# Two bidirectional WKV layers in a fused kernel: the division by Ln and Exp on ScalarE, and ScalarE's own Silu

**Profiler page.** The page is one execution under the profiler, slowest core; times in us unless marked ns, Lnnn a source line. Parts: engine busy times, 40 slices in busy tenths (PEclk is TensorE's granted clock), DMA queues, the critical chain, the costliest instruction groups (busy, mean ns, idle before and its releaser), DMA issues. The chain is left out here.

```text
span 1118.3 us, 15391 instructions
## 1 busy us (share of the span) xinstructions
PE 799.5 (71%) x3948; PEld 610.0 (55%) x3949; DVE 917.1 (82%) x971; ACT 525.4 (47%) x858; POOL 452.7 (40%) x352
## 2 busy tenths in 40 slices
PE   1018859778999589949849769889834667678765
PEld 1017637557676477849749658778722333333332
DVE  6999994986831189989989979999926999999885
ACT  3335533323211344543534525454314888888884
POOL 3863313413257442453271554464044444552210
PEclk9999879889999899978969869999956799998998
DMA  3327662320034835544553555564157344431111
GB/s 119 99 78 240 231 216 76 132 85 1 20 123 170 281 118 173 192 130 165 185 157 134 176 169 166 169 211 157 39 191 185 74 97 103 104 91 42 38 38 38
DMA packets 66217, 145.81 MB, mean 130 GB/s; under 512 B 7731, under 2 KB 7731, under 8 KB 65907
## 3 DMA queue, kind: packets, MB, share of 16 engines
q1 hardware_dynamic: 56438, 120.02, 32.2%
q0 software_dynamic: 9728, 25.17, 8.8%
HBM read 103.75 MB, written 41.42 MB: 130 GB/s over the span
## 5 line engine op out<-in xcount | busy, mean ns | idle before, releaser
L1081 PE MATMUL ps<-wuh,ah 128*128 x376 | 138.1, 367 | 68.6 <-POOL wul L844 65.0
L844 POOL TENSOR_TENSOR wul<-rawu,wuh 128x704 f32 (+1 forms) x64 | 117.1, 1859 | 124.0 <-ACT wuh L887 124.0
L1081 PE MATMUL ps<-wul,ah 128*128 x376 | 131.2, 349 | 0.0
L1081 PE MATMUL ps<-wuh,al 128*128 x376 | 131.0, 348 | 0.0
L1081 PEld LDWEIGHTS ps<-wuh,ah 128*128 128x128 f32 x376 | 79.5, 211 | 78.8 <-issue 78.6
L848 POOL TENSOR_TENSOR wdl<-rawd,wdh 128x512 f32 (+3 forms) x48 | 68.5, 1454 | 95.1 <-ACT wdh L895 95.1
L1411 PE MATMUL ps_i<-wq,xqT 128*128 128x512 bf16 x256 | 76.1, 464 | 35.8 <-DVE pre L1358 34.7
L917 ACT ACTIVATE gatev<-ps 128x352 f32<-128x352 f32 x47 | 21.6, 460 | 130.5 <-DVE piece L1008 59.3
L1081 PEld LDWEIGHTS ps<-wul,ah 128*128 128x128 f32 x376 | 79.6, 212 | 0.1
L648 PE MATMUL ps_u<-xh,s13h 128*128 128x512 f32 (+1 forms) x192 | 79.6, 415 | 0.0
L1081 PEld LDWEIGHTS ps<-wuh,al 128*128 128x128 f32 x376 | 79.4, 211 | 0.0
(11 more groups left out here) (214 smaller groups left out, 2400.6 us busy)
## 6 DMA issues: line engine op xcount, KB each, us to landing
rawu<-w SPq DMA_DIRECT2D x64, 352.0 KB, 4.1
rows_in<-xslots SPq DMA_DIRECT2D x47, 256.0 KB, 3.5
yslots<-y_sb SPq DMA_DIRECT2D x47, 256.0 KB, 2.4
xslots<-zero SPq DMA_DIRECT2D x9, 1280.0 KB, 6.9
k_in<-kT SPq DMA_DIRECT2D x32, 256.0 KB, 3.0
raw<-wp SPq DMA_DIRECT2D x16, 512.0 KB, 4.7
rawd<-w SPq DMA_DIRECT2D x32, 256.0 KB, 4.4
piece<-wp SPq DMA_DIRECT2D x16, 512.0 KB, 5.2
```

Source lines behind the costliest of these rows:

```text
L844: pool.tensor_tensor(buffer(wul, n, j), rawu[:, j], f32(buffer(wuh, n, j)), ALU.subtract).then_inc(s["pool_lo"], 1)
L1081: last = pe.matmul(ps[:, p, 0:F], l_[:, p, c], r_, start=(c == 0 and k == 0), stop=(c == CK - 1 and k == 2))
```

**Starting point.**

| What | Value |
|---|---|
| time, median of 3 runs | 1123.96 us (1123.3 to 1126.18) |
| the profiled execution: its own time, its span | 1120.05 us, 1118.3 us |
| busy over the span: PE, DVE, ACT, POOL | 799.5, 917.1, 525.4, 452.7 us |
| DVE busy in 62 to 325 us (rest of the first stage) | 215.24 of 263 us; PE 201.95, granted clock 0.91 |
| DVE busy in 372 to 840 us (experts and layer-1 mixer) | 403.00 of 468 us; PE 358.56, granted clock 0.87; ACT 196.71 |
| DVE busy in 700 to 800 us | 98.67 of 100 us |
| the reciprocal in the expert stage (L1031), 16 times | 3343 ns each |
| writes of `ratio` in the expert stage (L987) | 12 at a mean of 1873 ns, 4 at a mean of 743 ns, same shape |

**Reference program.**

```
def wkv(r, k, v, w, u, time_emb):            # called with r = x, k = v = the side input
    tf = sigmoid(sum(time_emb, -1))
    decay = exp(-exp(w)) * (0.5 + 0.5 * tf)
    ek = exp(min(k, 30)); ekv = ek * v
    nf, df = forward scans  (a = a * decay + ekv_t,  b = b * decay + ek_t)
    nb, db = the same scans, reversed in time
    euk = exp(min(u + k, 30))
    num = nf + nb - ekv + euk * v
    den = df + db - ek + euk
    return sigmoid(r) * (num / max(den, 1e-8)) * (0.8 + 0.2 * tf)

layer 0:  h = wkv(x, ...);  x1 = x + sum over the top 2 of 16 experts of weight * swiglu_e(h) + swiglu_shared(h)
          swiglu(t) = (silu(t @ w1.T) * (t @ w3.T)) @ w2.T      # expert width 352, shared width 704
layer 1:  h = wkv(x1, ...); x2 = x1 + bitlinear(layer_norm(gelu(silu(bitlinear(h)))))   # inner width 2048
```

**Patch.** In both mixers `1/den` is no longer VectorE's reciprocal. ScalarE takes `Ln` and then `Exp` with scale -1 of the denominator, and VectorE applies one Newton step that is folded into the products: `(den*inv - 2) * (num * -k * inv)`. In the first stage the sigmoid of `r` is `0.5 * (1 + tanh(r/2))`, the factor 0.5 being folded into `half_out`, where before it was `1 + exp(-r)` inside the denominator. The VectorE part of a unit is cut in three: `scan_dve`, `sum_dve` and `divide_dve`, and `divide_dve(u)` comes behind `scan_dve(u + 1)`. `fw` is doubled for that. Both feed-forward gates use ScalarE's `Silu` instead of `Tanh` and an extra product on VectorE. In the expert stage the two backward scans, the sum and the rounding of the weight pieces move to other parts of the block triple, ScalarE no longer waits for the rounding in front of the gate, and the ternary copy and the load of a piece come one part later.

```diff
-                dve.tensor_scalar(ofac[:], tf[:], 0.2, 0.8, ALU.mult, ALU.add).then_inc(s["tf"], 1)
+                dve.tensor_scalar(ofac[:], tf[:], -0.2, -0.8, ALU.mult, ALU.add).then_inc(s["tf"], 1)
+                dve.tensor_scalar(half_out[:], tf[:], -0.1, -0.4, ALU.mult, ALU.add).then_inc(s["tf"], 1)
...
             def prep_dve(dve, u):
                 p = u % 2
                 dve.wait_ge(s[f"k_in{p}"], landed(u))
-                dve.tensor_scalar(ev[:, p, 1], k_in[:, p], 30.0, None, ALU.min).then_inc(s["k_clipped"], 1)
+                wait(dve, s["mixed_ready"], u - 1)
+                dve.tensor_scalar(ev[:, p, 1], k_in[:, p], 30.0, None, ALU.min).then_inc(s["clipped"], 1)
                 dve.tensor_scalar(uv[:, p, 1], k_in[:, p], wu_sb[:, 1, u % CK:u % CK + 1], 30.0,
-                                  ALU.add, ALU.min).then_inc(s["uk_clipped"], 1)
+                                  ALU.add, ALU.min).then_inc(s["clipped"], 1)
 
             def prep_act(act, u):
                 p = u % 2
-                act.wait_ge(s["k_clipped"], u + 1)
+                act.wait_ge(s[f"x_in{p}"], landed(u))
+                act.activation(x_in[:, p], x_in[:, p], ACT.Tanh, scale=0.5).then_inc(s["gate"], 1)
+                act.wait_ge(s["clipped"], 2 * u + 1)
                 act.activation(ev[:, p, 1], ev[:, p, 1], ACT.Exp).then_inc(s["ek_ready"], 1)
-                act.wait_ge(s["uk_clipped"], u + 1)
+                act.wait_ge(s["clipped"], 2 * u + 2)
                 act.activation(uv[:, p, 1], uv[:, p, 1], ACT.Exp).then_inc(s["eu_ready"], 1)
-                act.wait_ge(s[f"x_in{p}"], landed(u))
-                act.activation(x_in[:, p], x_in[:, p], ACT.Exp, scale=-1.0).then_inc(s["ex"], 1)
-                act.wait_ge(s["ex"], 2 * u + 1)
-                act.activation(x_in[:, p], x_in[:, p], ACT.Copy, bias=1.0).then_inc(s["ex"], 1)
+
+            def invert_act(act, u):
+
+                p = u % 2
+                act.wait_ge(s["step"], 3 * u + 3)
+                act.activation(ev[:, p, 1], fw[:, p, 1], ACT.Ln).then_inc(s["inv"], 1)
+                act.wait_ge(s["inv"], 2 * u + 1)
+                act.activation(ev[:, p, 1], ev[:, p, 1], ACT.Exp, scale=-1.0).then_inc(s["inv"], 1)
 
             def prep_pool(pool, u):
                 p = u % 2
...
                 pool.wait_ge(s["eu_ready"], u + 1)
                 pool.tensor_tensor(uv[:, p, 0], uv[:, p, 1], k_in[:, p], ALU.mult).then_inc(s["uv_ready"], 1)
 
-            def mix_dve(dve, u):
-                b, c, p = u // CK, u % CK, u % 2
-                d = decay[:, 0, b, c:c + 1]
+            def scan_dve(dve, u):
+                p = u % 2
                 held = ps_d[:, u:u + 1].to_broadcast([P, T])
-                steps = 8
                 dve.wait_ge(s["ev_ready"], u + 1)
-                wait(dve, s["mixed_ready"], u)
+                wait(dve, s["mixed_ready"], u - 1)
+                wait(dve, s["step"], 3 * u - 2)
                 for j in range(2):
-                    dve.tensor_tensor_scan(fw[:, j], held, ev[:, p, j], 0.0,
-                                           ALU.mult, ALU.add).then_inc(s["step"], 1)
+                    dve.tensor_tensor_scan(fw[:, p, j], held, ev[:, p, j], 0.0,
+                                           ALU.mult, ALU.add).then_inc(s["scan"], 1)
                 for j in range(2):
                     dve.tensor_tensor_scan(bw[:, j, ::-1], held, ev[:, p, j, ::-1], 0.0,
-                                           ALU.mult, ALU.add).then_inc(s["step"], 1)
-                dve.wait_ge(s["step"], steps * u + 4)
-
-                dve.scalar_tensor_tensor(out=fw[:, :, 0:T - 1], in0=bw[:, :, 1:T], scalar=d, in1=fw[:, :, 0:T - 1],
-                                         op0=ALU.mult, op1=ALU.add).then_inc(s["step"], 1)
+                                           ALU.mult, ALU.add).then_inc(s["scan"], 1)
+
+            def sum_dve(dve, u):
+                b, c, p = u // CK, u % CK, u % 2
+                dve.wait_ge(s["scan"], 4 * u + 4)
+
+                dve.scalar_tensor_tensor(out=fw[:, p, :, 0:T - 1], in0=bw[:, :, 1:T], scalar=decay[:, 0, b, c:c + 1],
+                                         in1=fw[:, p, :, 0:T - 1], op0=ALU.mult, op1=ALU.add).then_inc(s["step"], 1)
                 dve.wait_ge(s["uv_ready"], u + 1)
-                dve.wait_ge(s["step"], steps * u + 5)
-                dve.tensor_tensor(fw[:], fw[:], uv[:, p], ALU.add).then_inc(s["step"], 1)
-                dve.wait_ge(s["step"], steps * u + 6)
-
-                dve.wait_ge(s["ex"], 2 * u + 2)
-                dve.scalar_tensor_tensor(out=fw[:, 1], in0=fw[:, 1], scalar=1e-8, in1=x_in[:, p],
-                                         op0=ALU.max, op1=ALU.mult).then_inc(s["step"], 1)
-                dve.wait_ge(s["step"], steps * u + 7)
-                dve.reciprocal(fw[:, 1], fw[:, 1]).then_inc(s["step"], 1)
-                dve.wait_ge(s["step"], steps * u + 8)
+                dve.wait_ge(s["step"], 3 * u + 1)
+                dve.tensor_tensor(fw[:, p], fw[:, p], uv[:, p], ALU.add).then_inc(s["step"], 1)
+                dve.wait_ge(s["step"], 3 * u + 2)
+                dve.tensor_scalar(fw[:, p, 1], fw[:, p, 1], 1e-8, None, ALU.max).then_inc(s["step"], 1)
+
+            def divide_dve(dve, u):
+
+                b, p = u // CK, u % 2
+                dve.wait_ge(s["inv"], 2 * u + 2)
+                dve.tensor_tensor(uv[:, p, 1], fw[:, p, 1], ev[:, p, 1], ALU.mult).then_inc(s["newton"], 1)
+                dve.scalar_tensor_tensor(out=fw[:, p, 0], in0=fw[:, p, 0], scalar=half_out[:, b:b + 1], in1=ev[:, p, 1],
+                                         op0=ALU.mult, op1=ALU.mult).then_inc(s["newton"], 1)
+                dve.wait_ge(s["newton"], 3 * u + 2)
+                dve.scalar_tensor_tensor(out=fw[:, p, 0], in0=uv[:, p, 1], scalar=-2.0, in1=fw[:, p, 0],
+                                         op0=ALU.add, op1=ALU.mult).then_inc(s["newton"], 1)
+                dve.wait_ge(s["gate"], u + 1)
                 wait(dve, s["mixed_read"], u - 1)
                 wait(dve, s["x_lo"], u - 1)
-                dve.scalar_tensor_tensor(out=mixed[:, p], in0=fw[:, 0], scalar=unit_out[:, b, c:c + 1], in1=fw[:, 1],
-                                         op0=ALU.mult, op1=ALU.mult).then_inc(s["mixed_ready"], 1)
-
-            return load, load_k, prep_dve, prep_act, prep_pool, mix_dve
+                dve.wait_ge(s["newton"], 3 * u + 3)
+                dve.scalar_tensor_tensor(out=mixed[:, p], in0=x_in[:, p], scalar=1.0, in1=fw[:, p, 0],
+                                         op0=ALU.add, op1=ALU.mult).then_inc(s["mixed_ready"], 1)
+
+            return load, load_k, prep_dve, prep_act, invert_act, prep_pool, scan_dve, sum_dve, divide_dve
...
-                def tanh(b, f):
+                def silu(b, f):
                     n = SFT * b + f
                     r = rows_of(f)
                     act.wait_ge(s["up_done"], n + 1)
                     if f < 2:
                         wait(act, s[f"y_out{f}"], 16 * 2 * b)
-                    act.activation(th[0:r, f % 2], ps_u[0:r, f % 2, 0], ACT.Tanh, scale=0.5).then_inc(s["tanh"], 1)
+                    act.activation(th[0:r, f % 2], ps_u[0:r, f % 2, 0], ACT.Silu).then_inc(s["silu"], 1)
...
                 prep_act(act, 1)
+                invert_act(act, 0)
                 for b in range(B + 1):
                     for c in range(CK):
                         if b == 2 and c == 0:
...
                             x_hi(b, c)
                         if CK * b + c + 2 < NUNIT:
                             prep_act(act, CK * b + c + 2)
+                        if CK * b + c + 1 < NUNIT:
+                            invert_act(act, CK * b + c + 1)
...
-                            tanh(b - 1, f)
+                            silu(b - 1, f)
...
                 def hidden(b, f):
                     n = SFT * b + f
                     r = rows_of(f)
-                    dve.wait_ge(s["tanh"], n + 1)
-
-                    dve.scalar_tensor_tensor(out=th[0:r, f % 2], in0=th[0:r, f % 2], scalar=1.0, in1=ps_u[0:r, f % 2, 0],
-                                             op0=ALU.add, op1=ALU.mult).then_inc(s["silu"], 1)
                     dve.wait_ge(s["silu"], n + 1)
                     wait(dve, s["h_lo"], n - 1)
-                    dve.scalar_tensor_tensor(out=hf[0:r, f % 2], in0=th[0:r, f % 2], scalar=0.5, in1=ps_u[0:r, f % 2, 1],
-                                             op0=ALU.mult, op1=ALU.mult).then_inc(s["hidden"], 1)
+                    dve.tensor_tensor(hf[0:r, f % 2], th[0:r, f % 2], ps_u[0:r, f % 2, 1], ALU.mult).then_inc(s["hidden"], 1)
...
                 dve.wait_ge(s["held"], 1)
-                mix_dve(dve, 0)
+                scan_dve(dve, 0)
+                sum_dve(dve, 0)
                 for b in range(B + 1):
                     for c in range(CK):
                         u = CK * b + c
+                        if u + 1 < NUNIT:
```

(152 more changed lines are left out.)

**After the run.** Run time went up by 10.5%.

With the change the kernel takes 1239.7 us (median of 4, 1237.26 to 1240.28) against 1125.07 us before (median of 4, 1123.3 to 1126.43): a ratio of 1.1054, 95% interval 1.1013 to 1.1095. It is 115 us slower, where 34 us were forecast.

The account below looks back on a forecast made before the run. DVE and PE share the first stage, where PE would wait longer; DVE is 98.67 us busy of 100 late in the expert stage. 1124 + 48 (first-stage wait) - 8 (clock) - 5 (expert net) = about 1159; predicted 1158 us, 1112 to 1188.

Parts of the forecast that it names:

- 48 - 8 = 40 us: First stage: 48 us lost in three batches by waiting and the late down projection, less 8 for a higher PE clock.
- 30 us saved by a shorter VectorE: Expert stage: less VectorE work per unit saves 30 to 50 us at best; 30 entered the sum.
- 25 given back by ScalarE: Expert stage: ScalarE's table loads, Ln and Exp delay the next block's split, taking back 25 us; net -5.
- VectorE waits, so TensorE waits about 9.1 us in an iteration: First stage: PE waits after an up pair for Silu 0.6, product 0.7, four scans 4.8 and division 3.0 us.
- The iteration becomes 21.5 us: First stage: 1.5 + 10.9 + 9.1 = 21.5 us instead of 16 to 17, twice a batch.
- The term for the turn and logits: First stage: PE's turn and logits, put at 1.5 us of the 21.5 us iteration.
- The two tiles: First stage: PE's two up tiles, put at 10.9 us of the 21.5 us iteration.
- 16 us in each of three batches: First stage: two longer iterations and a down projection about 6 us late cost some 16 us a batch, 48 in all.
- 8 us back from a higher clock: First stage: more idle time on PE may bring a higher granted clock (0.91 before); 8 us taken off.
- VectorE loses some 80 us of work: First stage: reciprocals and gate products removed, about three products a unit added; DVE loses some 80 us of its 917.
- Four table loads a unit in the expert stage: Expert stage, ScalarE: Ln, Exp, Tanh and Silu probably share no one table; four loads a unit of 1.28 us each.
- 5 us more on ScalarE in front of the next block's copy, 25 us in all: Expert stage: four loads a unit with Ln and Exp put 5 us before the next block's split; 25 us given back.

**Why the prediction was wrong.**

The forecast was 1158 us, 1112 to 1188; 1239.7 were measured. The direction was right and the size was not. Both causes had been named, and both were priced too low. They weigh about the same: undone one at a time they give back 54.7 and 53.4 us of the 115.

**In the first stage: the order on VectorE.** The change divides unit u+1 only behind the gate products of the iteration and the four scans of unit u+2, and TensorE has to turn that unit before its next two up-projection tiles. This stage grew by 77.1 us (last write of `mixed` at 367.1 instead of 290.0). With the division put ahead of the gates again, and every table load left in, the kernel took 1185.0 us and the stage shrank by 52.4 us. The forecast had this stage at 48 - 8 = 40 us.

**In the expert stage: ScalarE's time for the division. This is the step of the forecast that failed most.** The forecast was 30 us saved by a shorter VectorE and 25 given back by ScalarE, -5; measured were +42.7, from 448.4 to 491.1 us. With VectorE's reciprocal put back there alone the kernel took 1186.3 us and the stage 437.6, though VectorE had 32 us more to do in it. So the division on ScalarE costs 53.5 us there on balance, with what it saves VectorE already taken off, where 25 were put down as the whole cost; the rest of the change saves 10.8. One table for Exp and Ln, with the division left on ScalarE, gave back 24.0 us in this stage. Spare work of the same length on ScalarE at the same place, bound to nothing, cost 39.2 us, and in the middle block of the three 20.5 us.

Point by point:

- *VectorE waits, so TensorE waits about 9.1 us in an iteration.* Right: Silu, gate product, four scans and the division have no gap between them, and the wait in the trace is 8.69 us.
- *The iteration becomes 21.5 us.* Too low: 24.85. The term for the turn and logits was taken at 1.5 us and is 2.47 us behind the wait (250.25 to 252.72). The two tiles were taken at 10.9 us, as they run at 2.4 GHz. They take 13.7 us, most of the difference because ten to twelve matmuls behind the wait start 0.43 us apart, as at 1.2 GHz.
- *16 us in each of three batches.* Too low: between the writes of `mixed` of units 4, 8, 12 and the last the stage lost 23, 23 and 24 us (66.0 to 88.9, 82.4 to 105.7, 55.5 to 79.3). The sum priced two iterations of a batch at about 5 us each. All three with tiles pay: in the second batch the turns stood 12.3, 15.7 and 17.1 us apart and now 21.2, 24.85 and 24.5. The first iteration of a batch had no wait at all before, and lost 9 us. (By the turns that batch lost 18 us, as the writes of `mixed` run ahead of their turns by varying amounts.) The iteration with the down projection passed hardly any loss on: it went from 34.9 to 35.4 us in the first batch and from 32.5 to 25.0 in the second. Another 7.0 us were lost ahead of unit 4, where there are no tiles; the sum had nothing for them.
- *8 us back from a higher clock.* Wrong in sign. More idle time on TensorE did not leave it more of the high clock: the granted clock of this stage fell from 0.90 to 0.82. In the iterations with tiles the long wait is followed by microseconds at 1.2 GHz.
- *VectorE loses some 80 us of work.* Right in kind, 100 us. But the stages did not get shorter by it: after the change VectorE was busy 337.8 of 491 us in the expert stage and no longer the engine that filled it.
- *Four table loads a unit in the expert stage.* Right: 64 loads of 1.283 us there, 116 in all. The Trainium skill ("ScalarE: Activation LUTs", section "Table sets: the hidden batching unit") says that `Ln` followed by `Exp` takes one load, as one set holds both. Here the trace shows two, one in front of each, in all 32 units; in these runs the one load is had only where that set is loaded explicitly.
- *5 us more on ScalarE in front of the next block's copy, 25 us in all.* The 5 us are right: ScalarE's burst of loads and mixer activations at the end of three blocks is 6.3 us, of which the two `Exp` that stood there before are 1.2. Over 16 units that is some 80 us, and the forecast took a third of it as paid. At least 53.5 were. The stage had been read as bound by VectorE, since VectorE was busy 98.67 us of 100 late in it (from 700 to 800 us). But ScalarE, in its own program order, copies the rows that the next up-projection waits for, and the copy stands behind the burst. After the change VectorE waits 87.8 us for this copy, 8.3 us before, and TensorE 37.0 us for what VectorE makes of it, 13.6 before.

What stays open: with the division ahead and one table the first stage is still 10.8 us longer than before. 7.0 of them lie ahead of unit 4, where there are no gate products. VectorE waits at least 1.36 us a unit for the inverse, which makes 22 us in 16 units if all of it counted. And two of its operations take longer there than in the changed kernel (the second sum 2.13 instead of 1.22 us in nine of the 16 units, the clip of the denominator 1.40 instead of 0.43 us in ten), while the first sum of a unit mostly takes 1.27 instead of 2.29 us. In the trace of that kernel each of these slow ones runs beside a product of GpSimd, which takes up to 2.28 instead of 1.28 us there, and the same two operations are fast in every unit where 0.3 us of such a product or less falls beside them. That the two hold each other up is what this suggests; no run tested it, and no run separates these shares.

**What to carry to other kernels.**

Moving work off the busiest engine did not help here, because the instruction that another engine waits for moved back in that engine's program order. So follow the result that TensorE needs next, and count what stands in front of it after the change. Before a function goes to ScalarE, write down the sequence of functions with their tables as it will run, and look at what stands behind that burst. And the engine that fills a stage before a change need not be the one that sets its length after: VectorE was 98.67% busy late in the expert stage before, yet in the changed kernel 32 us more of work on it, and 59 us less on ScalarE, made that stage 53 us shorter.

**What the runs showed of the hardware.**

- A table load is 1.283 us each time, and the neighbours follow with no further gap: of the pair of loads around `Ln`, one starts at 700.66, its activation at 701.95. The Trainium skill ("ScalarE: Activation LUTs", section "What ACT_TABLE_LOAD costs") adds a drain of about 1380 ns to a switch. This trace shows none: an `Exp` that started at 700.02 and took 0.62 us was followed by the load at 700.66.
- With no explicit load, `Ln` and the `Exp` behind it each load, 32 times each in the two stages; with the common table loaded explicitly in front of each unit the kernel had 73 loads instead of 116, for the same activations.
- In this kernel a wait of 8.7 us on TensorE costs more than itself: about 1 us in the turn and the logits, and 2 us or more in the tiles behind it, at 1.2 GHz. Before the change a wait of 3.2 us had the same after it: 2.47 us for turn and logits instead of 1.24, and nine matmuls 0.43 us apart.
